# Signs instead of one-hot rows in a node map, and a new order in a GRU stage over all nodes

### Which function is being tuned?

```python
h = jnp.maximum(_layernorm(x, axis=-1), 0.0)
x = x + _L3_gnn_ref(h, edge_attr_4, node_vec, ...)

def _L3_gnn_ref(x, edge_attr, deg_hist, ...):
    m = x @ W
    ...
    cnt = jax.ops.segment_sum(ones, dst, num_segments=n_nodes)
    s1 = jax.ops.segment_sum(h, dst, num_segments=n_nodes)
    ...
    has = (cnt > 0)[:, None]
    mn = jnp.where(has, jax.ops.segment_min(h, dst, num_segments=n_nodes), 0.0)
    ...
    out = jnp.concatenate([m, out], axis=-1) @ Wpost + bpost
    gi = out @ Wih + bih
    gh = x @ Whh + bhh
    r = jax.nn.sigmoid(ir + hr)
    z = jax.nn.sigmoid(iz + hz)
    n = jnp.tanh(i_n + r * h_n)
    return (1.0 - z) * n + z * x
```

### What does the change do?

In the node map ScalarE writes, for each group of edges, the signs of h - (high part) - 0.5 for 197 values of h; half the difference of neighbours is the one-hot row, and VectorE takes these half differences once, of the finished sums in PSUM. The sign loop stands in ScalarE's program behind its weight loads. In the all-nodes stage the order of the operations is changed on GpSimd, ScalarE, TensorE and VectorE; what is computed stays.

```diff
--- before.py
+++ after.py
@@ -628,8 +628,9 @@
         HOT_LO = [TY[k][:].rearrange("p a (b l) -> p (a b) l", l=256) for k in range(2)]
 
         def hot_hi(k, c):
-            return words((SQ, Y)[c // 4][k]).bitcast(BF16)[:, (c % 4) * HIN:(c % 4 + 1) * HIN]
+            return words((SQ, Y)[c // 4][k]).bitcast(BF16)[:, (c % 4) * 256:(c % 4) * 256 + HIN + 1]
         hist = words(G[0])[:, 0:2 * HIN].rearrange("p (a h) -> p a h", h=HIN)
+        below = [big[6][:, 512 + a * 256:512 + a * 256 + HIN] for a in range(2)]
         upto = words(G[1])[:, 0:P]
         group_one, group_sum = words(G[1])[:, P:P + HIN], big[7][:, 512:512 + HIN + 1]
         last_i, lane_i, pair_i, quarter_i, half_i, row_f = (
@@ -671,14 +672,22 @@
                 act.wait_ge(sem("blocks cleared"), len(BLOCKS))
                 for t, v in loads[1::2]:
                     act.dma_start(t, v).then_inc(sem("weights loaded"), 16)
+                act.wait_ge(sem("groups"), 5)
+                for i in range(NPAIR):
+                    if i >= 2:
+                        act.wait_ge(sem("counted"), i - 1)
+                    for c in range(8):
+                        n = 8 * i + c
+                        nc.scalar.activation(hot_hi(i % 2, c), numbers[:, 0:HIN + 1], ACT.Sign, bias=hi_f[:, n:n + 1]).then_inc(sem("steps"), 1)
 
             @block.tensor
             def _(pe):
                 for i in range(NPAIR):
-                    pe.wait_ge(sem("hot"), 16 * i + 16)
+                    pe.wait_ge(sem("hot"), 8 * i + 8)
+                    pe.wait_ge(sem("steps"), 8 * i + 8)
                     for c in range(8):
                         for a in range(2):
-                            ins = nc.tensor.matmul(PS[6 + a][:, 0:HIN], HOT_LO[i % 2][:, c, a * P:(a + 1) * P], hot_hi(i % 2, c),
+                            ins = nc.tensor.matmul(PS[6 + a][:, 0:HIN + 1], HOT_LO[i % 2][:, c, a * P:(a + 1) * P], hot_hi(i % 2, c),
                                                    start=(i + c == 0), stop=(i == NPAIR - 1 and c == 7))
                     ins.then_inc(sem("counted"), 1)
                 pe.wait_ge(sem("order"), 1)
@@ -737,7 +746,7 @@
                 dve.wait_ge(sem("numbers"), 1)
                 nc.vector.tensor_copy(numbers, numbers_i).then_inc(g, 1)
                 dve.wait_ge(g, 2)
-                nc.vector.tensor_copy(hi_f, hi_i).then_inc(g, 1)
+                nc.vector.tensor_scalar(hi_f, hi_i, -1.0, -0.5, ALU.mult, ALU.add).then_inc(g, 1)
                 nc.vector.tensor_copy(lo_f, lo_i).then_inc(g, 1)
                 dve.wait_ge(g, 5)
                 for i in range(NPAIR):
@@ -746,10 +755,13 @@
                     for c in range(8):
                         n = 8 * i + c
                         nc.vector.tensor_scalar(HOT_LO[i % 2][:, c, :], numbers, lo_f[:, n:n + 1], None, ALU.is_equal).then_inc(sem("hot"), 1)
-                        nc.vector.tensor_scalar(hot_hi(i % 2, c), numbers[:, 0:HIN], hi_f[:, n:n + 1], None, ALU.is_equal).then_inc(sem("hot"), 1)
                 dve.wait_ge(sem("counted"), NPAIR)
                 for a in range(2):
-                    nc.vector.tensor_copy(hist[:, a, :], PS[6 + a][:, 0:HIN]).then_inc(sem("histogram"), 1)
+                    nc.vector.tensor_scalar(below[a], PS[6 + a][:, 0:HIN], 0.5, None, ALU.mult).then_inc(sem("below"), 1)
+                for a in range(2):
+                    dve.wait_ge(sem("below"), a + 1)
+                    nc.vector.scalar_tensor_tensor(out=hist[:, a, :], in0=PS[6 + a][:, 1:HIN + 1], scalar=0.5, in1=below[a],
+                                                   op0=ALU.mult, op1=ALU.subtract).then_inc(sem("histogram"), 1)
                 w = sem("where steps")
                 nc.vector.memset(group_one, 1.0).then_inc(w, 1)
                 nc.vector.memset(group_sum[:, 0:1], 0.0).then_inc(w, 1)
@@ -2016,9 +2028,9 @@
                 for i in range(6):
                     biased(i, i // 2, i)
                 for i in range(UNITS):
+                    combine(i, i % 2)
                     if unit_exists(i + 6):
                         biased(i + 6, i // 2 + 3, (i + 6) % CYCLE)
-                    combine(i, i % 2)
                     for q in range(2 * i, 2 * i + 2):
                         if q < 8 * len(AHEAD):
                             ahead(q)
@@ -2053,13 +2065,12 @@
                     square(i, i % 2, i)
                 roots(0, 0)
                 roots(2, 2)
-                square(4, 0, 0)
                 ht(0, 0)
                 ht(1, 1)
                 nc.scalar.preload_act_table_set("sigmoid_and_others")
                 gate_r(0, 0)
                 gate_z(0, 0)
-                square(5, 1, 1)
+                square(4, 0, 0)
 
                 def body(i, n, j):
                     k = j % 2
@@ -2067,18 +2078,17 @@
                     if not (isinstance(i, int) and i < 2):
                         act.wait_ge(sem("d f"), i - 1)
                     nc.scalar.activation(ND[k], PS[7][:, 0:DW], ACT.Tanh, bias=col(C_DIN)).then_inc(sem("d n"), 1)
+                    if unit_exists(i + 1):
+                        gate_r(i + 1, 1 - k)
+                        gate_z(i + 1, 1 - k)
                     if unit_exists(i + 2):
                         ht(i + 2, (j + 2) % 4)
-                    if unit_exists(i + 1):
-                        gate_r(i + 1, 1 - k)
-                    if k == 0 and unit_exists(i + 4):
+                    if k == 1 and unit_exists(i + 3):
                         load_log_exp(act)
-                        roots(i + 4, j % 4)
+                        roots(i + 3, (j + 3) % 4)
                         nc.scalar.preload_act_table_set("sigmoid_and_others")
-                    if unit_exists(i + 1):
-                        gate_z(i + 1, 1 - k)
-                    if unit_exists(i + 6):
-                        square(i + 6, k, (j + 6) % 4)
+                    if unit_exists(i + 5):
+                        square(i + 5, 1 - k, (j + 5) % 4)
                 units(act, body)
 
             @block.tensor
@@ -2093,12 +2103,13 @@
 
                 def gates(i, j):
                     pe.wait_ge(sem("d ht"), i + 1)
+                    nc.tensor.matmul(PS[5][:, 0:DW], bd["dr"][:], HTD[j], start=True, stop=True).then_inc(sem("d gate r"), 1)
+                    nc.tensor.matmul(PS[6][:, 0:DW], bd["hn"][:], HTD[j], start=True, stop=True).then_inc(sem("d hn"), 1)
                     if not (isinstance(i, int) and i == 0):
                         pe.wait_ge(sem("d z"), i)
+                    nc.tensor.matmul(PS[4][:, 0:DW], bd["dz"][:], HTD[j], start=True, stop=True).then_inc(sem("d gate z"), 1)
+                    if not (isinstance(i, int) and i == 0):
                         pe.wait_ge(sem("d n"), i)
-                    nc.tensor.matmul(PS[5][:, 0:DW], bd["dr"][:], HTD[j], start=True, stop=True).then_inc(sem("d gate r"), 1)
-                    nc.tensor.matmul(PS[6][:, 0:DW], bd["hn"][:], HTD[j], start=True, stop=True).then_inc(sem("d hn"), 1)
-                    nc.tensor.matmul(PS[4][:, 0:DW], bd["dz"][:], HTD[j], start=True, stop=True).then_inc(sem("d gate z"), 1)
                     nc.tensor.matmul(PS[7][:, 0:DW], bd["din"][:], HTD[j], start=True, stop=False)
 
                 def finish(i):
@@ -2118,10 +2129,10 @@
 
                 def body(i, n, j):
                     finish(i)
+                    if unit_exists(i + 1):
+                        gates(i + 1, (j + 1) % 4)
                     if unit_exists(i + 2):
                         turn(i + 2, j % 2)
-                    if unit_exists(i + 1):
-                        gates(i + 1, (j + 1) % 4)
                     if began(i - 1):
                         back(i - 1, 1 - j % 2)
                 units(pe, body)
@@ -2164,19 +2175,12 @@
                 normal(0, 0, 0)
                 normal(1, 1, 1)
                 centre(4, 0, 4)
-                variance(4, 0, 0)
                 reset(0, 0)
-                normal(2, 0, 2)
-                centre(5, 1, 5)
 
                 def body(i, n, j):
                     k = j % 2
-                    if began(i - 2):
-                        output(i - 2, n - 1, k, (j + 6) % CYCLE)
-                    if unit_exists(i + 5):
-                        variance(i + 5, 1 - k, (j + 5) % 4)
-                    if unit_exists(i + 3):
-                        normal(i + 3, 1 - k, (j + 3) % 4)
+                    if unit_exists(i + 2):
+                        normal(i + 2, k, (j + 2) % 4)
                     dve.wait_ge(sem("d n"), i + 1)
                     if not (isinstance(i, int) and i < 2):
                         dve.wait_ge(sem("d f"), i - 1)
@@ -2186,8 +2190,12 @@
                     nc.vector.tensor_tensor(FD0[k], FD0[k], ZD[k], ALU.mult).then_inc(sem("d z(h - n)"), 1)
                     if unit_exists(i + 1):
                         reset(i + 1, 1 - k)
-                    if unit_exists(i + 6):
-                        centre(i + 6, (j + 6) % 4, (j + 6) % CYCLE)
```

(6 more changed lines are left out.)

### Where does the old version spend its time?

How to read it: one execution, slowest core, us unless ns; L and a number is a source line. 1 busy time by engine, 2 the same in 40 slices (tenths; PEclk the granted TensorE clock), 3 DMA queues, 4 the chain that set the end, 5 groups by cost and what they waited for, 6 DMA issues and landing times. The chain is left out here.

```text
span 2718.5 us, 27152 instructions
## 1 busy us (share of the span) xinstructions
PE 1887.3 (69%) x5928; PEld 939.8 (35%) x5928; DVE 1975.1 (73%) x3542; ACT 987.0 (36%) x1677; POOL 1583.0 (58%) x1463
## 2 busy tenths in 40 slices
PE   2459999996666654426555126467878699999895
PEld 1324444443444432212221112134434244443342
DVE  6948778775888864655554675879998588887773
ACT  0000000000111123434544005556666467776563
POOL 3656666774655536657774222356665247777775
PEclk9969999998777767767777557789999799999997
DMA  2124444443211213311111333222222445554441
GB/s 71 28 77 114 131 133 114 133 133 73 50 48 48 48 25 117 116 60 24 25 26 22 105 127 117 91 66 85 84 79 73 109 126 146 148 144 146 124 135 43
DMA packets 154298, 242.29 MB, mean 89 GB/s; under 512 B 45017, under 2 KB 72900, under 8 KB 153381
## 3 DMA queue, kind: packets, MB, share of 16 engines
q1 hardware_dynamic: 111870, 203.58, 24.1%
q0 software_dynamic: 38400, 37.35, 7.5%
q10 hardware_dynamic: 3958, 0.63, 0.1%
HBM read 183.38 MB, written 66.71 MB: 92 GB/s over the span
## 5 line engine op out<-in xcount | busy, mean ns | idle before, releaser
L1148 POOL DMA_INDIRECT G<-ta,ST x400 | 395.4, 989 | 220.0 <-issue 113.1
L1033 PE MATMUL ps<-big,W0S 128*128 128x512 f32 x800 | 353.9, 596 | 7.5 <-DVE big L1073 7.5
L2245 POOL DMA_INDIRECT out_dram<-XG,SCT x200 | 245.6, 1228 | 104.1 <-issue 104.1
L890 ACT ACTIVATE SQ<-XC 128x512 f32<-128x512 f32 x100 | 63.0, 630 | 538.5 <-DVE XC L885 538.5
L970 POOL DMA_INDIRECT G<-in_x_dram,ST x200 | 197.7, 989 | 88.1 <-issue 64.4
L1033 PEld LDWEIGHTS ps<-big,W0S 128*128 128x128 f32 x800 | 149.2, 191 | 177.7 <-issue 169.8
L919 DVE TENSOR_TENSOR_SCAN S<-FL,CR,ps 64x512 f32<-64x512 bf16 x100 | 127.7, 1277 | 91.8 <-PE ps L1056 89.9
L2238 POOL DMA_INDIRECT XD<-tb,ST x120 | 140.7, 1172 | 90.6 <-ACT ST L1142 54.6
L1153 PE MATMUL ps<-ident,H 128*128 128x128 f32 x300 | 60.9, 337 | 189.8 <-DVE H L906 186.8
L72 ACT ACT_TABLE_LOAD x57 | 73.1, 1283 | 318.8 <-PEq L68 314.8
L978 POOL DMA_INDIRECT XG<-in_x_dram,ST x136 | 137.7, 1012 | 77.9 <-issue 46.0
(11 more groups left out here) (454 smaller groups left out, 4972.0 us busy)
## 6 DMA issues: line engine op xcount, KB each, us to landing
ta<-XD SPq DMA_DIRECT2D x50, 256.0 KB
Y<-XD SPq DMA_DIRECT2D x50, 256.0 KB, 2.4
W0S<-ew_d SPq DMA_DIRECT2D x25, 512.0 KB
TY<-rcnt_d SPq DMA_DIRECT2D x25, 512.0 KB
ta<-in_x_dram SPq DMA_DIRECT2D x25, 500.0 KB, 5.5
tb<-in_x_dram SPq DMA_DIRECT2D x25, 500.0 KB, 6.2
G<-in_x_dram SPq DMA_DIRECT2D x50, 224.0 KB
out_dram<-XG SPq DMA_DIRECT2D x50, 224.0 KB
```

The costliest lines, as they stand in the source:

```text
L1033: ins = nc.tensor.matmul(PS[2 + 2 * h + m][:], W0S[:, g, 2 * m:2 * m + 2, :].rearrange("p l o -> p (l o)"), MASKED[h][g], start=(g == 0), ...
L1148: nc.gpsimd.indirect_dma_start(G[k][:, c, :], None, table, bass.IndirectOffsetOnAxis(ap=ST[k][:, 0, c:c + 1], axis=0)).then_inc(sem(f"{nam ...
L2245: nc.gpsimd.indirect_dma_start(out, bass.IndirectOffsetOnAxis(ap=SCT[:, k, c:c + 1], axis=0), ROW[k][:, c, :], None, bounds_check=N - 1, o ...
```

### What were the times without the change?

| | |
|---|---|
| time, median of 3 | 2720.85 us (2716.64 to 2722.42) |
| profiled execution, its own time | 2720.15 us |
| its span | 2718.5 us |
| VectorE busy | 1975.1 us, 73% |
| TensorE matmul busy | 1887.3 us, 69% |
| GpSimd busy | 1583.0 us, 58% |
| ScalarE busy | 987.0 us, 36% |
| 1790 to 2130 us: VectorE, TensorE, ScalarE, GpSimd busy | 302.18, 272.43, 220.22, 204.35 us |

### What happened to the run time?

Run time stayed within half a per cent, up by 0.29%.

| | before | after |
|---|---|---|
| time, median of 12 | 2718.96 us (2715.58 to 2725.59) | 2727.30 us (2722.46 to 2732.79) |
| span of the profiled execution | 2718.5 us | 2725.7 us |
| VectorE busy | 1975.1 us | 1881.5 us |
| ScalarE busy | 987.0 us | 1059.6 us |

The ratio is 1.0029, with a 95% interval of 1.0019 to 1.0039: the kernel became 8.3 us slower, although VectorE, the engine with most busy time, lost 94 us of it.

What follows compares the result with a forecast made beforehand. Both stretches lie on the path; ScalarE was to bound the node map's loop after the change, while VectorE bounded the all-nodes stage before it. Node map +9 us and all-nodes stage -17 us made -8 us: 2713 us, range 2692 to 2731.

Steps and rivals of the forecast that it cites:

- the late start: Node map: ScalarE bounds the loop and cannot begin its signs before its last weight load is issued at 72.2 us.
- The length of a sign: Node map: about 0.42 us for 197 columns, 0.31 us a step, 62 us for 200; 9 us later in all.
- The stall beside GpSimd: All-nodes stage: VectorE operations with both operands in SBUF last until GpSimd's addition ends; about 1.35 us a unit goes.
- What the all-nodes stage gains: All-nodes stage: 6.45 us a unit instead of 6.8, 0.35 less, over 50 units 17 us.
- the unit with the table loads: All-nodes stage, every second unit: the two table loads hold ScalarE for about 6.7 us.
- The other side: All-nodes stage: tanh behind square and table loads keeps 6.8 us a unit; node map's 9 us remain, 2730 us; slower 0.21.

### Why was the prediction wrong?

**The outcome and its main cause.** The kernel became 0.29% slower, 8.3 us. The main cause is the place of the sign loop in ScalarE's program: it could not start before the engine had issued its weight loads, at 71.4 us, and so the node map ended 16.4 us later than before. With the signs alone the kernel took 2739.36 us against 2721.24, 18.1 us more; with the same signs and the weight loads moved to SyncE's program it took 2710.47 us, 10.8 us less than before. The new order of the all-nodes stage alone took 2711.55 us, 9.7 us less than before, too little to make up for it. The prediction had the late start, and added 9 us of loss and 17 us of gain to a kernel 8 us faster. Both terms failed: the loss of 18.1 us alone takes that forecast gain away, and the gain of 9.7 us instead of 17 turns what is left into a loss.

**The late start: right.** The prediction said that both stretches lie on the path, that ScalarE would take over as the bound of the node map, and that it could start only behind its last load, at 72.2 us. It started at 71.43 us, and none of the node map's 16.4 us was made up behind it: the all-nodes stage began 20.3 us later.

**The length of a sign: mis-sized.** The prediction took 0.31 us a step, 62 us for 200, and so 9 us of loss (0.42 less 0.1 us, its own terms, would be 0.32 us and about 11 us of loss). A sign measured 448 ns, and 351 ns from start to start: 70 us for 200, and 16.4 us of loss. The interpolation went from an 8-column operation with a bias column (301 ns) to a 512-column one without (630 ns). The operations with a bias column are longer, and the profile of the kernel before had it: of two operations of the same 8 columns, the one with a bias column takes 301 ns and this one, without, 209 ns:

```profile
L901 ACT ACTIVATE SM<-SM 128x8 f32<-128x8 f32 x15 | 3.1, 209 | 0.5
```

In the all-nodes stage, at 500 columns, it is 665 to 678 ns with a bias column and 582 ns without. With 630 + 92 = 722 ns at 512 columns the interpolation gives 301 + 189/504 x 421 = 459 ns for 197 columns, and with 0.1 us of overlap 72 us for 200. The Trainium skill, "ScalarE: Activation LUTs", section "What ACT_TABLE_LOAD costs", states 280 ns + 0.833 ns a column for an operation with a bias column, and 93 ns of overlap: as an estimate from that page 444 ns and 351 ns a step. The trace agrees, with 448 and 351 ns.

**The stall beside GpSimd: right in mechanism, worth nothing in the new order.** The prediction said that VectorE operations with both operands in SBUF are held until GpSimd's addition ends, and that the new order takes this away. The subtraction h - n fell from 1319 to 680 ns and the normalising operation from 1401 to 685 ns. With the node map as before and the new order, but GpSimd's two additions put back in their old order, the normalising operation rose to 1.64 to 1.68 us, while reductions and operations with a PSUM operand kept 0.68 us. The Trainium skill, "GPSIMD Engine Reference", section "Specifications", says that GpSimd shares its SBUF interfaces with VectorE and contends with VectorE instructions of two SBUF inputs; these durations agree. But that kernel, with the stall back, took 2707.05 us, 4.5 us less than the 2711.55 us without it, the intervals overlapping, and a steady unit took 6.7 us on average in both. In the new order another bound had taken over.

**What the all-nodes stage gains: mis-sized.** The prediction started from 6.8 us a unit, took off 1.35 us of stall, put in 0.6 us of wait for tanh, let ScalarE hold every second unit, with its table loads, for 6.7 us, and came to 6.45 us; 0.35 us less over 50 units made 17 us. (By its own terms the two kinds are 6.05 and 6.7 us, 6.38 on average.) The kind without loads was right: it takes 5.96 us. The term that failed is the unit with the table loads: ScalarE's chain there is 7.40 us. In it the second sigmoid and the copy of the turned rows wait 0.43 and 0.59 us for TensorE, whose four gate multiplications come first in the new order, and only then come the loads; no run took these two waits out, so how much of the missing 0.7 us is theirs is not shown. That the loads are what makes this unit long is shown: with the node map as before and the new order, but these loads taken out of the loop, the unit fell to 5.96 us and the kernel to 2675.32 us, 45.2 us below the kernel before.

The two kinds average 6.68 us, against 7.0 before, both in the steady part (from the sixth to the 42nd tanh of 50): the new order replaced a bound by VectorE with one by ScalarE's chain, 0.32 us shorter. That this comes near the forecast 0.35 is luck. The 6.8 us was a mean that took in the faster units at the end, 0.2 us too low for the steady part, about as much as 6.45 us was too low for the new order. And the difference was not to be had 50 times: 36 steady units gave 11.6 us, the start of the stage 3.9 us, and the last eight steps from tanh to tanh lost 2.7 us (48.0 us before, 50.6 after); there the kernel before had no stall to lose, its last nine subtractions took 0.67 to 0.68 us. Together that is the 12.8 us of the profiled execution; with the order alone the kernel was 9.7 us faster from end to end.

**The other side.** The prediction's way to a slower kernel let the all-nodes stage gain nothing and the node map lose 9 us, 2730 us. The time came near it, 2727.3 us, by luck: that stage did gain, and the node map lost nearly twice as much.

**What stays open.** Between the node map and the all-nodes stage the profiled execution of the changed kernel lost about 4 us. The stretch from the writing of the node map to the first addition of the all-nodes stage was 1627.7 us before and 1631.6 us after, and in the other profiled executions, none of which changes anything in it, 1624.1 (new order alone), 1628.9 (early signs), 1629.1 (GpSimd's old order), 1630.2 (no table loads) and 1630.6 us (signs alone). With one execution each, these 4 us cannot be told from scatter. No run has both the early signs and the new order; if their gains of 10.8 and 9.7 us add up, as the two halves of the change did, that kernel would take about 2701 us, an estimate from these runs.

### What carries over to other kernels?

Work that goes to an idle engine begins where it stands in that engine's program: look at what the engine's queue still issues (here 27 us of weight loads) before taking its idle time for free. When durations are interpolated, both ends must have the same operands; a bias column was about 0.09 of a sign's 0.45 us here, by comparison with operations without one. Before a stall is priced, ask which engine sets the pace without it: here 1 us of stall in a unit cost nothing once ScalarE's table loads bounded the loop. And a gain per unit, taken from a steady stretch, counts only for the units that are like it, here 36 of 50.

### What did the runs show of the hardware?

The hold between VectorE and GpSimd goes both ways. With GpSimd's additions in their old order, its sum of n and z(h - n), 1.24 us long in the new order alone, took 1.69 us when it began 0.18 us into VectorE's 0.77 us centring, and VectorE's next operation with two SBUF operands then ended 0.55 us after that addition, in 1.73 us instead of 0.685.

The 0.55 us are the same in other places: in the kernel before, the subtractions of 2.04 us ended 0.545 to 0.549 us after GpSimd's addition and the normalising operations of 2.30 us 0.547 to 0.562 us after it. In the changed kernel the centring still runs into the end of GpSimd's bias addition; it ends 0.547 to 0.551 us after it, mostly at 0.77 us of length. So the new order took the long holds away, not every one.
